# One iteration of a graph layer's first step copied out of its loop, and its work at the seam and at the end put in another order

### What does this kernel compute?

```python
h = jnp.maximum(_layernorm(x, axis=-1), 0.0)
for _ in range(2):                       # MESSAGE_STEPS
    h_i = h[src]
    h_j = h[dst]
    edge_input = jnp.concatenate([h_i, h_j, edge_attr], axis=-1)
    m_ij = jax.nn.relu(edge_input @ We1 + be1) @ We2 + be2
    m = jax.ops.segment_sum(m_ij, dst, num_segments=N)
    h = h + m
return x + h + bias
```

### What does the change do?

- In the last iteration of step 0, TensorE fetches nothing for groups u = 2 and u = 3, and POOL gathers all four tiles of group u = 3. VectorE builds no selection matrices for them. POOL's and TensorE's loops lose an iteration, which stands as code of its own behind them, in both steps.
- At the seam, TensorE's transpose of the next fetch's ids, VectorE's selection matrices for step 1, its last additions, and ScalarE's picks for group 1 of step 1 stand at other places.
- In step 1 the last two tiles use banks 6 and 0, their degree products stand ahead of the last group's sum, and each tile has its own addition and store. What is kept of x and the norm for them is computed ahead of the last addition of messages.
- On the queue of the sync engine (SP) the first loads of groups 2 and 3 stand behind the stores of P.

```diff
@@ -119,6 +119,7 @@
...
         bank = [ctx.enter_context(nc.psum_tensor(f"bank{b}", [P, 512], fp32)) for b in range(8)]
+        tail_bank = [bank[6], bank[0]]
         window_ids_ps = bank[2][:, 0:WINDOW]
@@ -214,7 +215,8 @@
...
             first = s == 0 and isinstance(i, int) and i == 0
-            return by_dma[u] * (s * ITERS + i) + (0 if first else TILES - by_dma[u])
+            closed = u >= SPREAD and (s > 0 or (isinstance(i, int) and i == ITERS))
+            return by_dma[u] * (s * ITERS + i) + (TILES - by_dma[u]) * ((not first) + closed)
@@ -271,12 +273,15 @@
...
-            for u in range(U):
+            for u in range(2):
                 load_group(0, 0, u, True)
...
             for b, (t0, n) in enumerate(BATCHES):
+                if b == 0:
+                    for u in range(2, U):
+                        load_group(0, 0, u, True)
                 sp.wait_ge(q_staged, b + 1)
@@ -332,12 +337,12 @@
...
-            def windowed_group(s, i, u, first):
+            def windowed_group(s, i, u, first, whole=False):
                 if not first:
...
                 pool.sem_inc(groups_started, 1)
-                for j in range(TILES if first and s == 0 else by_dma[u]):
+                for j in range(TILES if whole else by_dma[u]):
                     nc.gpsimd.indirect_dma_start(gath[:, u, j, :], None, p_tab[s],
@@ -357,10 +362,12 @@
...
                     for u in range(U):
-                        windowed_group(s, 0, u, s == 0)
-                    with pool.Fori(1, ITERS) as i:
+                        windowed_group(s, 0, u, s == 0, whole=s == 0)
+                    with pool.Fori(1, ITERS - 1) as i:
                         for u in range(U):
                             windowed_group(s, i, u, False)
+                    for u in range(U):
+                        windowed_group(s, ITERS - 1, u, False, whole=s < STEPS - 1 and u >= SPREAD)
             with pool.Else():
@@ -454,6 +461,13 @@
...
+            def send_tail(s):
+
+                for j, staged in enumerate(((tail_p_staged, s + 1), (tile_staged, s * TURNS + LOOP_TILES + 1))):
+                    act.wait_ge(*staged)
+                    act.dma_start(out[(LOOP_TILES + j) * P:(LOOP_TILES + j + 1) * P, :], tail_out[:, j, 0, :]
+                                  ).then_inc(stored, 16)
+
             def send_tiles(s, t, n=1, split=False):
@@ -487,7 +501,7 @@
...
                         build_picks(s, i + 1, u + 2 - U, False)
-                    elif s < STEPS - 1:
+                    elif s < STEPS - 1 and u < U - 1:
                         build_picks(s + 1, 0, u + 2 - U, False)
@@ -516,7 +530,12 @@
...
                     windowed_iteration(s, ITERS - 1, True, last=True)
-                    send_tiles(s, LOOP_TILES, TAIL_TILES, split=True)
+                    if s < STEPS - 1:
+                        send_tiles(s, LOOP_TILES, TAIL_TILES, split=True)
+                        build_picks(s + 1, 0, 1, False)
+                    else:
+                        send_tail(s)
+                act.wait_ge(stored, 16 * (TURNS + 1))
             with act.Else():
@@ -529,7 +548,7 @@
...
                     send_tiles(s, LOOP_TILES, TAIL_TILES)
-            act.wait_ge(stored, 16 * TURNS)
+                act.wait_ge(stored, 16 * TURNS)
@@ -632,6 +651,19 @@
...
                 last.then_inc(msgs_summed, 1)
+
+            def start_tail(s):
+
+                pe.wait_ge(tile_staged, s * TURNS + LOOP_TILES)
+                for j in range(TAIL_TILES):
+                    nodes = slice((LOOP_TILES + j) * P, (LOOP_TILES + j + 1) * P)
+                    nc.tensor.matmul(tail_bank[j][:, 0:C], deg_one[:, nodes], tail_rows[:, :], start=True, stop=False)
+
+            def finish_tail(s):
+
+                for j, done in enumerate((tail_p_prod, tile_prod)):
+                    nodes = slice((LOOP_TILES + j) * P, (LOOP_TILES + j + 1) * P)
+                    nc.tensor.matmul(tail_bank[j][:, 0:C], msgT[:, nodes], w2[:, :], start=False, stop=True).then_inc(done, 1)
@@ -662,17 +694,21 @@
...
-            def windowed_iteration(s, i, first, tile, first_tile=False):
+            def windowed_iteration(s, i, first, tile, first_tile=False, closing=False):
                 for u in range(U):
...
                         update_tiles(s, i - LAG, first_tile and s == 0)
-                    if u == U - 1:
+                    if u == U - 1 and not closing:
                         pe.wait_ge(src_onehot_ready, U * (s * ITERS + i) + U)
...
                         spread_ids(i + 1)
-                    if not first or (s > 0 and u >= SPREAD):
+                    if closing and s < STEPS - 1 and u >= SPREAD:
+                        if u == SPREAD:
+                            pe.wait_ge(rows_joined, FETCHES * (s * ITERS + i) + 1)
+                            pe.sem_inc(rows_fetched, U - SPREAD)
+                    elif not first or (s > 0 and u >= SPREAD):
                         fetch_rows(s, i, u)
@@ -726,13 +762,22 @@
...
                     windowed_iteration(s, LAG, False, True, True)
-                    with pe.Fori(LAG + 1, ITERS) as i:
+                    with pe.Fori(LAG + 1, ITERS - 1) as i:
                         windowed_iteration(s, i, False, True)
-                    for k in (GROUPS - 2, GROUPS - 1):
-                        sum_messages(s, s * GROUPS + k, k % U, False)
+                    windowed_iteration(s, ITERS - 1, False, True, closing=True)
+                    sum_messages(s, s * GROUPS + GROUPS - 2, (GROUPS - 2) % U, False)
+                    if s < STEPS - 1:
+                        pe.wait_ge(src_onehot_ready, U * ITERS)
+                        spread_ids(ITERS)
+                    else:
+                        start_tail(s)
+                    sum_messages(s, s * GROUPS + GROUPS - 1, (GROUPS - 1) % U, False)
                     pe.wait_ge(msgs_added, (s + 1) * GROUPS)
                     pe.wait_ge(rows_joined, FETCHES * (s + 1) * ITERS)
-                    update_tiles(s, LOOP_TILES, False, TAIL_TILES)
+                    if s < STEPS - 1:
+                        update_tiles(s, LOOP_TILES, False, TAIL_TILES)
+                    else:
+                        finish_tail(s)
             with pe.Else():
@@ -925,7 +970,11 @@
...
                 for u in range(U):
-                    if u < U - 1 and not opening and not (first and u + 1 < SPREAD):
+                    closing = last and s < STEPS - 1
+                    if closing and SPREAD <= u + 1 < U:
+                        if u == SPREAD:
+                            dve.sem_inc(src_onehot_ready, U - SPREAD)
+                    elif u < U - 1 and not opening and not (first and u + 1 < SPREAD):
                         build_src_onehot(s, i, u + 1)
@@ -934,17 +983,35 @@
...
                         add_gathered(s, seq, it, (u - 1) % U, opening)
-                    if u == U - 1 and not (last and s == STEPS - 1):
+                    if u == U - 1 and not last:
                         build_src_onehot(s, i + 1, 0)
...
                         split_tiles(s, i - LAG - 1)
-                    if u in PE_GROUPS and not opening:
+                    if closing and u == PE_GROUPS[-1]:
+                        dve.wait_ge(rows_fetched, U * (s * ITERS + i) + U)
+                        dve.sem_inc(rows_joined, 1)
+                    elif u in PE_GROUPS and not opening:
                         join_rows(s, i, PE_GROUPS.index(u))
...
                     finish_tiles(s, i - LAG, first_tile)
+
+            def finish_tail(s):
+
+                for j, (made, done) in enumerate((((tail_p_prod, s + 1), tail_p_staged),
+                                                  ((tile_prod, s * TURNS + LOOP_TILES + 1), tile_staged))):
+                    dve.wait_ge(*made)
+                    nc.vector.tensor_tensor(tail_out[:, j, 0, :], tail_bank[j][:, 0:C], tail_out[:, j, 1, :], ALU.add
+                                            ).then_inc(done, 1)
+
+            def keep_tail(s):
+
+                dve.wait_ge(p_stored[s], 16 * TURNS)
+                dve.wait_ge(q_stored[s], 16 * TURNS)
+                keep_residual(LOOP_TILES, TAIL_TILES, tail_out[:, :, 1, :])
+                dve.wait_ge(residual_kept, LOOP_TILES + 1)
@@ -1008,6 +1075,8 @@
...
                         split_tiles(s - 1, LOOP_TILES, TAIL_TILES)
+                        for u in range(1, SPREAD):
+                            build_src_onehot(s, 0, u)
                     windowed_iteration(s, 0, True, False)
@@ -1016,16 +1085,20 @@
...
                     windowed_iteration(s, ITERS - 1, False, True, last=True)
+                    add_gathered(s, s * GROUPS + GROUPS - 1, rows_before(s, ITERS, U - 1), U - 1, False)
                     add_messages(s, bases[0], (s + 1) * GROUPS - 3, (GROUPS - 3) % U, False)
-                    if s < STEPS - 1:
-                        for u in range(1, SPREAD):
-                            build_src_onehot(s + 1, 0, u)
```

(10 more changed lines are left out.)

### What does the profiler show before the change?

One profiled execution on the slowest core, in us unless ns is written; L12 is line 12 of the kernel. 1 busy time (PEld: TensorE's weight loads), 2 busy tenths in 40 slices (PEclk: granted clock), 3 DMA queues, 4 the chain that ended last, 5 costly groups with the idle time before them and its releaser, 6 DMA issues.

```text
span 974.3 us, 25720 instructions
## 1 busy us (share of the span) xinstructions
PE 916.2 (94%) x6738; PEld 711.0 (73%) x6738; DVE 569.7 (58%) x1281; ACT 436.5 (45%) x785; POOL 706.4 (72%) x755
## 2 busy tenths in 40 slices
PE   5499999999999999999989889999999999999997
PEld 5377777777777777777757768777777777777775
DVE  7466566566666665666644555565655656556553
ACT  4644444454354444543523445354443544445442
POOL 6677777777777777767717777777777777777773
PEclk9689999999999999999979999999999999999998
DMA  6533444344443444433413344443434333343331
GB/s 193 139 103 108 113 114 112 110 116 112 107 119 109 115 110 109 116 109 108 114 41 104 104 111 107 109 115 103 115 104 112 110 108 112 106 109 108 111 111 46
DMA packets 118484, 106.76 MB, mean 110 GB/s; under 512 B 53654, under 2 KB 86812, under 8 KB 118460
## 3 DMA queue, kind: packets, MB, share of 16 engines
q1 hardware_dynamic: 82492, 52.75, 19.0%
q0 software_dynamic: 23360, 47.89, 18.7%
q10 hardware_dynamic: 12608, 5.84, 2.1%
HBM read 98.18 MB, written 8.19 MB: 109 GB/s over the span
## 4 chain that ended last, share of the span: by engine, by line
PE 52%; DMA 23%; issue 9%; POOL 8%; DVE 4%; SPq 1%; ACT 1%; DVEq 1%; POOLq 0%; ACTq 0%
PE bank L605 24%; DMA gath<-p_tab,src_idx 16%; PE bank L595 10%; PE bank L625 10%; DMA src_idx<-src_groups 8%; POOL gath L341 8%; PE bank L631 2%; PE bank L657 1%; PE bank L658 1%; PE bank L546 1%; DVE act_in L871 1%; PE bank L613 1%; SPq L247 0%; DVEq L876 0%; DVE rest L822 0%
## 5 line engine op out<-in xcount | busy, mean ns | idle before, releaser
L341 POOL DMA_INDIRECT gath<-p_tab,src_idx x730 | 690.1, 945 | 253.1 <-issue 198.9
L448 ACT ACTIVATE act_in<-act_in 128x512 f32<-128x512 f32 x208 | 129.9, 624 | 276.4 <-DVE act_in L871 268.9
L605 PE MATMUL bank<-p_parts,src_onehot 128*128 128x384 bf16 x1275 | 228.5, 331 | 6.2 <-DVE gath L848 3.3
L595 PEld LDWEIGHTS bank<-rhs,lhs 97*128 97x128 f32 x1664 | 216.9, 195 | 23.6 <-issue 9.5
L595 PE MATMUL bank<-rhs,lhs 97*128 97x128 f32 x1664 | 223.8, 278 | 8.8 <-DVE act_in L871 8.7
L605 PE MATMUL bank<-p_parts,hT 128*128 128x384 bf16 x1275 | 230.2, 332 | 1.5 <-DVE gath L848 1.3
L871 DVE TENSOR_TENSOR act_in<-bank,gath 128x512 f32<-128x512 f32 x208 | 142.4, 684 | 148.1 <-DMA gath<-p_tab,src_idx 106.3
L625 PE MATMUL bank<-onehot,act_in 128*128 128x64 f32 x1664 | 212.0, 271 | 4.2 <-issue 3.7
L625 PEld LDWEIGHTS bank<-onehot,act_in 128*128 128x128 f32 x1664 | 205.6, 194 | 4.6 <-issue 4.5
L441 ACT ACTIVATE lhs<-dst_rows,window_neg 64x512 f32<-64x512 int32 x208 | 147.6, 709 | 87.6 <-DVE tile_out L921 70.0
L605 PEld LDWEIGHTS bank<-p_parts,src_onehot 128*128 128x128 bf16 x1275 | 120.9, 100 | 83.6 <-issue 6.5
(11 more groups left out here) (87 smaller groups left out, 307.4 us busy)
## 6 DMA issues: line engine op xcount, KB each, us to landing
dst_rows<-dst_row SPq DMA_DIRECT2D x208, 128.0 KB
lhs<-edge_t SPq DMA_DIRECT2D x208, 64.0 KB
gath<-p_tab,src_idx POOLq DMA_INDIRECT x730
rhs<-q_tab SPq DMA_DIRECT2D x208, 32.0 KB
src_idx<-src_groups SPq DMA_DIRECT2D x208, 2.0 KB
p_tab<-base_tab SPq DMA_DIRECT2D x6, 256.0 KB, 2.5
q_tab<-base_tab SPq DMA_DIRECT2D x6, 256.0 KB, 2.4
p_tab<-tile_out ACTq DMA_DIRECT2D x23, 64.0 KB
```

Source lines behind the costliest of these rows:

```text
L341: nc.gpsimd.indirect_dma_start(gath[:, u, j, :], None, p_tab[s], bass.IndirectOffsetOnAxis(ap=src_idx[:, u, j:j + 1], axis=0)).then_inc(ga ...
L448: nc.scalar.activation(act_in[:, u, :, :], act_in[:, u, :, :], ACT.Relu).then_inc(relu_done, 1)
L595: last = nc.tensor.matmul(bank[PRE_BANK[u]][:, j * C:(j + 1) * C], lhs[:, u, j * P:(j + 1) * P], rhs[:, u, :], start=True, stop=True)
L605: last = nc.tensor.matmul(fetched, src_onehots[u // SPREAD][:, t, :], p_parts[s][:, t, :, :].rearrange("p k c -> p (k c)"), start=(t == 0) ...
```

### How fast was the old version?

| what | value |
|---|---|
| time, median of three (lowest to highest) | 977.73 us (974.59 to 978.33) |
| the profiled execution's own time | 976.25 us |
| its span | 974.3 us |
| busy: PE, PEld, DVE, ACT, POOL | 94%, 73%, 58%, 45%, 72% |
| chain that ended last: PE, DMA, issue, POOL, DVE | 52%, 23%, 9%, 8%, 4% |
| granted TensorE clock, mean | 0.966 |
| granted clock from 110 to 470 us | 1.00 |
| granted clock from 490 to 500, 500 to 510, 510 to 520 us | 0.91, 0.50, 0.74 |
| granted clock from 960 to 974 us | 0.71 |
| POOL idle for the seam's P store | 21.4 us |

### What did the forecast say?

POOL was taken to bound step 1 and TensorE the end of step 0. Seam 6 us (7 less 1) plus end 1.6 made 7.6 us, from 977.7 to 970.1 us, with a range of 966 to 974.5.

### Did it help?

New time over old: 0.9897, so faster.

The changed kernel takes 967.15 us (median of four runs, 965.83 to 967.35), beside 976.52 us for the kernel before on the same chip (four runs, 974.59 to 978.33). The ratio is 0.9897 with a 95% interval of 0.9879 to 0.9914: 1.0% faster, 9 to 10 us.

The account below looks back on a forecast made before the run.

Parts of the forecast that it names:

- a full clock through the seam: Low end of the range: TensorE keeps full clock at the seam between steps 0 and 1, giving 966 us.
- What bounds each step: POOL's gathers bound step 1, TensorE the end of step 0; an earlier first gather brings the end forward equally.
- The rival that the copied-out iterations load their instructions at a cost on POOL in step 1: Copied-out iterations load instructions unhidden on POOL in step 1 and delay the seam, for 981 us; slower had chance 0.03.
- The two fetches, 4.4 us: Seam: dropping two TensorE fetches of 2.12 and 2.28 us in step 0's last iteration gains about 4.4 us.
- The wait ahead of the last sum, 2 us: Seam: TensorE's 1.88 us idle before the last group's sum, while VectorE builds a matrix, goes; about 2 us gained.
- The clock, 1 us: Seam: keeping TensorE busy may give back another 1 us of the tail tiles' products, granted 0.50 clock before.
- One us less for leaving loops earlier: Estimated 1 us loss for three engines leaving loops one iteration earlier and for waits the fetches used to hide.
- waits that the fetches used to hide: Seam: waits exposed once the fetches go, part of the estimated 1 us loss shared with leaving loops earlier.
- The two degree products of the end ahead of the last sum, 1.4 us: End of step 1: two degree products of 0.79 us, overlapping a little, move into idle time; 1.4 us gained.
- Each tile its own addition and store, 0.2 us: End of step 1: the first tile's add and store leave earlier, perhaps 0.2 us more gained.
- The P stores: Start: earlier P stores start step 0's gathers sooner, but POOL soon waits for VectorE's add anyway; gives nothing.

### Why was the prediction right in its course and too small in its sum?

The forecast was 7.6 us less, 970.1 us, with a range down to 966 for a full clock through the seam; measured were 9.4 us less between the medians, 967.15 us. The main cause is that step 1 is paced by POOL, which issues its gathers one behind the other, 1.25 us apart, from the first to the last, and that the first of them comes 7.1 us sooner (508.01 to 500.88 us); the seam, from TensorE's coming to the second half of step 0's last iteration to that gather, became 8.1 us shorter, from 21.67 to 13.60, because two fetches were dropped and the work behind them was put in another order. With the two fetches made on TensorE again it was 18.03 us and the time 971.48 us; with the old order of the seam's work put back it was 18.75 us and the time 973.42 us (beside both the kernel before took 978.68 us). The other part is the tail, 2.8 us from last gather to end.

- **What bounds each step (right).** The forecast said that POOL paces step 1 and TensorE the end of step 0. Between first and last gather lie 453.43 us before and 454.25 after. In all eight traces it is 453.4 to 454.5, so the 0.8 us of difference are within what this stretch varies by, with the iteration copied out of the loop or not. The rival that the copied-out iterations load their instructions at a cost on POOL in step 1 does not show. The start of the last iteration's second half lies at 485.9 to 487.5 us in the seven kernels with the change or most of it, and at 486.3 before; with the old order of the first loads it was 487.28 us, as in the kernel after. So the 0.9 us lost there are not the loads' doing.
- **The two fetches, 4.4 us (right).** Made on TensorE again beside the new order, they made the seam 4.4 us longer.
- **The wait ahead of the last sum, 2 us (right).** The forecast put down TensorE's idle 1.88 us to a selection matrix of VectorE. Between the last edge product and the last sum, 5.25 us became 3.50, and VectorE's addition of the last group's rows no longer stands behind that matrix (497.27 us, directly behind it, before; 491.86 after). With the old order and without the fetches it was 6.31 us. There the relu on ScalarE also stood behind picks for step 1, and how much the matrix and how much the picks cost was not measured apart. So the order was worth more beside the dropped fetches than alone: the two together gave 1.5 us more than one and the other by themselves.
- **The clock, 1 us (too small: the term was mis-sized).** It was 2.2 us: 1.0 from the last sum to the first tail product and 1.2 from there to P's addition. The forecast had 1 us in the tail tiles' products and nothing in the last sum ahead of them. P's four products follow each other every 0.72 us at half clock and every 0.42 us at full, and the last sum itself ran at half clock before (1.94 us, now 1.06). The clock of the kernel before fell at about 498.2 us, in the midst of 1.9 us without work on TensorE (497.20 to 499.08), and was 0.50 from 499 to 506. In the kernel after it was 1.00 until 499 us and fell at about 499.2, when P's part was done. So the fall was not avoided: it comes in all eight traces, and in the five with the new order of the seam's work 0.5 to 1.7 us behind the start of P's addition. With the old order and ten products that nobody reads in TensorE's wait, the clock fell all the same but was back for P's products, which then ran at full clock, and the seam was 1.0 us shorter. The Trainium skill, "TensorE: Matmul & The Clock Gate", Part 1, says that the half-rate state is the default and that "activity releases the throttle", with 1.2 and 2.4 GHz as the two states; the traces agree with the two levels, 0.50 and 1.00, and with the clock's return under work: under the ten products and the sum behind them it was back at 1.00 at about 498.1 us. It also fell under work, at about 494.7 us in the same trace, where the last idle time had been 0.91 us.
- **One us less for leaving loops earlier (wrong).** Nothing of the kind shows at the seam: TensorE goes from product to product, and POOL's last gathers of step 0 end at 488.8 us, 12.1 us ahead of the next. The other part of that term, waits that the fetches used to hide, is real in the old order only: there the way to the last sum grew by 1.1 us (5.25 to 6.31) once the fetches were gone, and the new order took it away.
- **The two degree products of the end ahead of the last sum, 1.4 us (right in size).** With them alone put back behind it, they cost 1.15 us up to the first addition and 1.6 us to the end of the trace, while the time rose by only 1.1 us, to 968.27, with overlapping intervals.
- **Each tile its own addition and store, 0.2 us (mis-sized).** From the last addition of messages to the end the kernel before took 7.1 us, and with only the degree products put back 6.2, which leaves 0.9 us for the separate banks, additions and stores. The first addition waits for one product now and not for four. The last sum also ran at a better clock, 1.20 us against 1.62; that was luck and not the change, since other runs with the same code there had 1.07 to 1.94.
- **The P stores (mechanism wrong, effect right).** It was forecast that stores ahead of two groups' loads start step 0's gathers sooner and that this gives nothing. The first gather came at 26.42 us, not sooner than 25.69. The last store waits for ScalarE's staging of P, which ends at 21.32 us, not for the queue. With the old order of the loads put back the first gather came at 26.59 us and the time was 965.95 us, no difference.

The forecast's terms summed to 7.6 us, in which the seam's 4.4, 2 and 1 were put down as 7. Measured were 8.1 at the seam and 2.8 in the tail, 10.9 in all, less the 1.8 us that the start and step 1 took longer, which lies within what the other traces vary by: 9.1 us between the spans. Between 7.6 and 10.9 lie 3.3 us: the clock's extra 1.2, the one us taken off for the loops, the 0.4 lost in the seam's sum, and the tail's extra 1.2 (0.7 for the separate banks and stores, 0.3 for the last sum, 0.2 for the degree products), less 0.5 by which fetches and wait came out smaller from before to after (4.1 and 1.75). Three of the steps missed to the same side, and the 1.8 us by which the other stretches came out longer took about half of that back; that the time lies so near the forecast is in part luck.

### What carries over to other kernels?

Find the engine that issues without a gap to the end, and look at what releases its first instruction: here the first gather of step 1 came at 499.5 to 508.0 us in the eight traces, and the last one 453.4 to 454.5 us behind it in every one. That the same us would vanish in the middle of step 1, where TensorE does not set the pace, is likely but was not tried. When engine time is taken out of a short chain, reorder the other engines' queues too, since what they do for later use (here a 1.0 us matrix and the picks) moves onto the path as soon as the chain reaches them sooner. Look at the granted clock of what runs behind such a wait and price that too: it was worth 2.2 us here, beside 1.75 for the wait. It depends on when the clock falls and does not come with the wait by itself.

### What was not expected of the hardware?

The clock fell while TensorE was at work. With the wait filled, the granted clock went from 1.00 to 0.50 at about 494.7 us, in the middle of back-to-back products, where the last idle time had been 0.91 us long; in the kernel after, an idle time of 0.53 us at 495.4 was followed by full clock for P's four products. So filling a wait from its beginning did not hold the clock, and what it won it won by bringing the clock back at about 498.1 us. In the five traces with the new order at the seam it fell at 497.3, 498.1, 499.2, 499.4 and 502.8 us, in four of them with products running. What makes it fall when it does is not shown.

The last sum of step 1 took 1.07, 1.20, 1.39, 1.58 and 1.94 us in five kernels whose code there is the same, each at another moment of the clock's fall. Single traces can't settle differences of that size in a tail of 10 us.
